# A block with cross-attention, self-attention and routed experts: weights, context and PSUM banks of the first pair of tiles in another order

### Which function is being tuned?

```python
x1 = layernorm(modality1, ln1_g, ln1_b)
x2 = layernorm(modality2, ln2_g, ln2_b)
q = x1 @ Wq + bq
k = x2 @ Wk + bk
v = x2 @ Wv + bv
scores = jnp.einsum('bqe,bke->bqk', q, k) * scaling
attn = jax.nn.softmax(scores, axis=-1)
ctx = jnp.einsum('bqk,bke->bqe', attn, v)
return ctx @ Wo + bo
```

### What was edited?

There are four parts.

- Loads: each slice of wqT now shares a semaphore with the slice of wkT of the same number (`fold(e)` and the joining matmuls wait for both), `ln2_rows` has one of its own, the first x tiles are loaded after slice 0, and context tile 1 is loaded ahead of `left_row`, wvT and wo, which were ahead of it.
- Banks: slice 2 of m2 goes to bank 0 (it was 3), and the joined biases to bank 1 (it was 5). The wait for `sc_nb` ahead of slice 2 is gone, and `join_biases` waits for `r_out` 2.
- TensorE: `probs_T(0)` no longer waits for `bvo`. Behind it, and ahead of `queries_T(1)`, which writes banks 0 and 1, TensorE waits for all three low parts of m2 (`m2_lo`) and for `bvo`; the wait for `m2_lo` in `context_sums` is gone.
- VectorE: the first half of the statistics of context tile 2, `query_second(1)` and `query_shift(1)` come after `context_max(0)`, not ahead of it; within pair 0, the second half of the statistics, `query_stats(2)` and `values_low(2)` come ahead of `probs_scaled(0)`.

```diff
-            sp.dma_start(ln2_rows, t_in["ln2_rows"]).then_inc(qk_in[0], 16)
+            sp.dma_start(ln2_rows, t_in["ln2_rows"]).then_inc(s["ln2_in"], 16)
             for e in range(KC):
                 part = slice(e * P, (e + 1) * P)
                 sp.dma_start(wkT[:, e, :], t_in["wkT"][part, :]).then_inc(qk_in[e], 16)
-                if e == 1:
+                sp.dma_start(wqT[:, e, :], t_in["wqT"][part, :]).then_inc(qk_in[e], 16)
+                if e == 0:
                     sp.dma_start(x_tiles[:, 0:2], x_dram[:, 0:2]).then_inc(s["x_in0"], 16)
-                sp.dma_start(wqT[:, e, :], t_in["wqT"][part, :]).then_inc(qk_in[e + 1], 16)
...
             load_ctxT(1)
+            load_ctx(1)
             sp.dma_start(left_row[0:B, :], t_in["ctx_768"][:, KEYS - 1, :]).then_inc(s["left_in"], 16)
             load_w(wvT, "wvT", s["vo_weights_in"])
             load_w(wo, "wo", s["vo_weights_in"])
-            load_ctx(1)
...
             for e in range(KC):
-                pe.wait_ge(qk_in[e + 1], 32 if e + 1 < KC else 16)
+                pe.wait_ge(qk_in[e], 32)
...
                     if k == 2:
                         roots_spread(0)
                         join_biases()
-                        pe.wait_ge(s["sc_nb"], 2)
                     for e in range(KC):
-                        mm = nc.tensor.matmul(bank[(6, 7, 3)[k]][:, :], wvT[:, e, k * P:(k + 1) * P], wo[:, e, :],
+                        mm = nc.tensor.matmul(bank[(6, 7, 0)[k]][:, :], wvT[:, e, k * P:(k + 1) * P], wo[:, e, :],
...
             def join_biases():
 
                 pe.wait_ge(s["bv_step"], KC + 1)
-                pe.wait_ge(s["left_bias"], 3)
+                pe.wait_ge(s["r_out"], 2)
                 for e in range(KC):
-                    mm = nc.tensor.matmul(bank[5][:, :], bv_total[:, e:e + 1].to_broadcast([P, P]), wo[:, e, :],
+                    mm = nc.tensor.matmul(bank[1][:, :], bv_total[:, e:e + 1].to_broadcast([P, P]), wo[:, e, :],
...
                     pe.wait_ge(s["pT"], 2 * tile + 2)
-                    if tile == 1:
-                        pe.wait_ge(s["m2_lo"], CC)
...
+                probs_T(pair)
                 if pair == 0:
+                    pe.wait_ge(s["m2_lo"], CC)
                     pe.wait_ge(s["bvo"], 1)
-                probs_T(pair)
                 pe.wait_ge(s["r_out"], 2 * pair + 2)
                 if not last:
                     queries_T(pair + 1)
...
+            dve.wait_ge(s["ln2_in"], 16)
             fold(0)
...
             query_stats(1)
-            ctx_stats(2, (0,))
-            query_second(1)
-            query_shift(1)
             for pair in range(PAIRS):
                 if pair:
                     sums_low(pair - 1)
                 context_max(pair)
                 context_left_probs(pair)
                 if pair == 0:
-                    ctx_stats(2, (1,))
+                    query_second(1)
+                    query_shift(1)
+                    ctx_stats(2, (0,))
+                    values_low(0)
                     dve.wait_ge(s["rows_in"], 32)
                     dve.wait_ge(s["bvo_ps"], 1)
                     bo = row("bo")[0:64, :]
-                    nc.vector.tensor_tensor(bo, bank[5][0:64, :], bo, ALU.add).then_inc(s["bvo"], 1)
-                    values_low(0)
-                    values_low(1)
+                    nc.vector.tensor_tensor(bo, bank[1][0:64, :], bo, ALU.add).then_inc(s["bvo"], 1)
...
                                                    ALU.mult, ALU.subtract).then_inc(s["bvo"], 1)
+                    values_low(1)
+                    ctx_stats(2, (1,))
+                    query_stats(2)
+                    values_low(2)
...
                 probs_scaled(pair)
-                if pair == 0:
-                    values_low(2)
-                    query_stats(2)
```

More of the change, by code:

```diff
@@ L66 @@
 ROWS_W = 2 * D + E
-SEMS = """const_in x_in0 x_in1 x_in left_in qk_in0 qk_in1 qk_in2 qk_in3 qk_in4 vo_weights_in self_qk_in self_vo_in
-rows_in cols_in ctxT_in0 ctxT_in1
+SEMS = """const_in x_in0 x_in1 x_in left_in qk_in0 qk_in1 qk_in2 qk_in3 vo_weights_in self_qk_in self_vo_in
+rows_in cols_in ln2_in ctxT_in0 ctxT_in1
 ctx_in0 ctx_in1 ctx_in2 ctx_in3
@@ L92, in program @@
         ctx_in = (s["ctx_in0"], s["ctx_in1"], s["ctx_in2"], s["ctx_in3"])
-        qk_in = (s["qk_in0"], s["qk_in1"], s["qk_in2"], s["qk_in3"], s["qk_in4"])
+        qk_in = (s["qk_in0"], s["qk_in1"], s["qk_in2"], s["qk_in3"])
         ctxT_in = (s["ctxT_in0"], s["ctxT_in1"])
@@ L843, in _ @@
                         act.wait_ge(s["m2_ps"], k + 1)
-                        nc.scalar.activation(m2[:, 0, k, :], bank[(6, 7, 3)[k]][:, :], ACT.Copy, scale=ln2_g_scaled[:, k:k + 1])\
+                        nc.scalar.activation(m2[:, 0, k, :], bank[(6, 7, 0)[k]][:, :], ACT.Copy, scale=ln2_g_scaled[:, k:k + 1])\
                             .then_inc(s["m2_hi"], 1)
@@ L1136, in values_low @@
                 dve.wait_ge(s["m2_hi"], k + 1)
-                nc.vector.scalar_tensor_tensor(m2[:, 1, k, :], bank[(6, 7, 3)[k]][:, :], ln2_g_scaled[:, k:k + 1], m2[:, 0, k, :],
+                nc.vector.scalar_tensor_tensor(m2[:, 1, k, :], bank[(6, 7, 0)[k]][:, :], ln2_g_scaled[:, k:k + 1], m2[:, 0, k, :],
                                                ALU.mult, ALU.subtract).then_inc(s["m2_lo"], 1)
```

### What does the profiler show before the change?

One profiled execution on the slowest core, in us unless ns is written; L12 is line 12 of the kernel. 1 busy time (PEld: TensorE's weight loads), 2 busy tenths in 40 slices (PEclk: granted clock), 3 DMA queues, 4 the chain that ended last, 5 costly groups with the idle time before them and its releaser, 6 DMA issues.

```text
span 564.5 us, 11023 instructions
## 1 busy us (share of the span) xinstructions
PE 485.6 (86%) x3598; PEld 276.2 (49%) x3599; DVE 380.8 (67%) x850; ACT 252.9 (45%) x392; POOL 111.0 (20%) x88
## 2 busy tenths in 40 slices
PE   5979989998898999767505799999999999999992
PEld 2734536645574868453402345444544445444441
DVE  5768897578979898887883666763665637663230
ACT  1404545644478494837201456551634426542130
POOL 1022212114050404003830011121112111121112
PEclk9999899999999999977556799999999999999998
DMA  8997669800049991441785477886674856743222
GB/s 312 402 395 291 224 237 404 333 1 0 1 159 380 380 364 44 150 150 75 262 266 149 129 234 235 231 271 168 201 221 105 264 140 205 223 80 70 56 56 38
DMA packets 56128, 111.56 MB, mean 198 GB/s; under 512 B 25216, under 2 KB 26272, under 8 KB 50976
## 3 DMA queue, kind: packets, MB, share of 16 engines
q1 hardware_dynamic: 25152, 87.64, 43.0%
q10 hardware_dynamic: 26640, 13.73, 10.2%
q0 software_dynamic: 4304, 9.77, 8.1%
HBM read 76.19 MB, written 29.43 MB: 187 GB/s over the span
## 4 chain that ended last, share of the span: by engine, by line
PE 59%; DVE 20%; DMA 6%; issue 5%; POOL 5%; ACT 2%; SPq 2%; ACTq 0%; POOLq 0%; DVEq 0%
PE bank L718 20%; PE bank L736 19%; PE bank L539 5%; PE bank L355 4%; DMA ctx_region<-in_ctx 4%; PE bank L523 3%; POOL routed_rows L1675 3%; DVE small L1083 2%; DVE small L1080 2%; DVE ctx_region L1326 1%; DMA routed_rows<-shared,ints 1%; PE bank L616 1%; POOL small L1610 1%; DVE ctx_region L1328 1%; PE bank L504 1%
## 5 line engine op out<-in xcount | busy, mean ns | idle before, releaser
L718 PE MATMUL bank<-wbuf,ctx_region 128*128 x504 | 115.9, 388 | 6.3 <-issue 5.1
L1460 DVE SCALAR_TENSOR_TENSOR wbuf<-ctx_region,wbuf 128x2048 f32 (+1 forms) x28 | 62.9, 2289 | 32.5 <-ACT wbuf L902 32.5
L1705 POOL DMA_INDIRECT out<-misc,ints x21 | 38.6, 1839 | 229.8 <-ACT misc L983 175.0
L718 PEld LDWEIGHTS bank<-wbuf,ctx_region 128*128 128x128 f16 x504 | 48.8, 100 | 65.6 <-issue 13.1
L902 ACT ACTIVATE wbuf<-ctx_region 128x2048 f32 (+1 forms) x28 | 51.9, 1902 | 29.5 <-issue 29.5
L736 PE MATMUL bank<-wbuf,actT 128*128 x264 | 58.8, 379 | 1.0 <-DVE actT L1570 1.0
L1610 POOL TENSOR_TENSOR small<-small 128x2 f32<-128x2 f32 (+2 forms) x25 | 27.0, 1086 | 163.5 <-DVE small L1056 160.8
L1002 ACT ACTIVATE ctxT_region<-bank 128x512 f32<-128x512 f32 x42 | 25.1, 597 | 67.2 <-PE bank L718 67.2
L736 PE MATMUL bank<-wbuf,xn 128*128 x240 | 53.4, 379 | 0.0
L539 PE MATMUL bank<-ctx_region,wbuf 128*128 128x256 f16 x384 | 43.3, 273 | 3.7 <-DVE ctx_region L1211 3.7
L1564 DVE CAST ctxT_region<-ctxT_region 128x1024 f16<-128x1024 f32 x21 | 14.6, 694 | 42.1 <-ACT ctxT_region L1002 42.1
(11 more groups left out here) (220 smaller groups left out, 777.5 us busy)
## 6 DMA issues: line engine op xcount, KB each, us to landing
ctx_region<-in_experts SPq DMA_DIRECT2D x28, 1024.0 KB
routed_rows<-ctxT_region SPq DMA_DIRECT2D x1, 16900.0 KB, 50.7
ctxT_region<-in_ctxT SPq DMA_DIRECT2D x8, 1542.0 KB, 12.6
ctx_region<-in_ctx SPq DMA_DIRECT2D x8, 1536.0 KB, 9.2
ctx_region<-routed_rows ACTq DMA_DIRECT2D x23, 260.0 KB, 4.1
wbuf<-in_experts SPq DMA_DIRECT2D x4, 1024.0 KB
out<-x ACTq DMA_DIRECT2D x8, 256.0 KB
wbuf<-in_wqT SPq DMA_DIRECT2D x4, 256.0 KB, 5.4
```

What stands on the lines that cost most here:

```text
L718: mm = nc.tensor.matmul(bank[half][:, :], xgT[:, b, x_part, k * P:(k + 1) * P], w16[:, ds(at + (w_part + k * EH + half * 512), 512)], star ...
L1460: nc.vector.scalar_tensor_tensor(w16[:, ds(at + (LOW + n * PIECE), PIECE)], src_[:, piece], W_SCALE, w16[:, ds(at + (HIGH + n * PIECE), PI ...
L1705: nc.gpsimd.indirect_dma_start(out, bass.IndirectOffsetOnAxis(idx[:, slot_no:slot_no + 1].bitcast(U32), axis=0), y_out[:, slot_no, :], Non ...
```

### How long did it take before?

| what | value |
|---|---|
| median of 3 runs | 567.48 us (566.58 to 569.79) |
| profiled execution | 566.58 us, span 564.5 us |
| TensorE busy in the span | 485.6 us, 86% |
| VectorE busy in the span | 380.8 us, 67% |
| 0 to 15 us | TensorE 8.21 us busy, VectorE 8.37 us, DMA 322 GB/s |
| 15 to 45 us | TensorE 25.65 us busy, VectorE 21.47 us, granted clock 0.94, DMA 395 GB/s |
| 45 to 75 us | TensorE 27.68 us busy, VectorE 26.00 us, granted clock 0.94, DMA 245 GB/s |
| 75 to 170 us | TensorE 88.73 us busy, VectorE 75.20 us, granted clock 1.00 |

### What was expected?

VectorE was taken to set the pace in the first 75 us where the change acts. `queries_low(1)` 0.8 us later plus 0.7 us for a slower TensorE made 1.5 us, carried to the end: 569.0 us, range 565.5 to 572.0.

### Did it help?

Slower: a run takes 0.72% more time than it did.

The changed kernel takes 572.83 us (median of 22 runs, 566.88 to 576.36), the kernel before 568.01 us (22 runs, 563.61 to 572.25). The ratio is 1.0072, with a 95% interval of 1.0049 to 1.0094, so about 4.1 us of 568. It leaves out the slow executions, those more than 1.5% above the fastest of their kernel, while the two medians, 4.8 us apart, are those of all.

A forecast was written before the change was run, and what follows sets the result against it.

The forecast's parts named there:

- context_max(0) starts 4.1 us sooner: Joining of m2: without the wait for context tile 1, its second slice ends earlier; `context_max(0)` starts near 42.1, not 46.22 us.
- VectorE gives the gain back: Behind `context_max(0)`: moved work makes 12.7 us 16.3, leaving 0.6 us of gain; last low part of m2 near 57.3 us.
- queries_low(1) is the last that is delayed: Queries of pair 1: `queries_low(1)` can't start before 61.6 us, 0.8 us later; 0.7 us more allowed for slower TensorE.
- almost never idle: VectorE, first 75 us: sets the pace, and from 33.45 us hardly idles until the first result of pair 0.
- The slower clock: TensorE, idle some 7 us ahead of `queries_T(1)`, may run slower for a while; 0.7 us allowed.
- The way named for a faster kernel: `queries_T(1)` early, TensorE keeps its clock: 3 us or so of earlier `context_max(0)` survive, 564.3 us; over 0.5% faster: 0.14.

### Why was the prediction right in direction and too small?

The forecast was 569.0 us (565.5 to 572.0), 1.5 us more than before; measured were 572.83 against 568.01 us, a ratio of 1.0072. The largest chance, 0.60, had gone to a change within 0.5%, and a slowdown of over 0.5% had been given 0.26. So the sign was forecast and the size was not.

**The main cause.** The change has a part that gains and two that lose more. With the new loads alone the kernel took 563.39 us, 0.8% less than before. VectorE's new order puts statistics and query work ahead of scaling the probabilities of pair 0; added to the new loads alone, it gave 571.18 us. Slice 2 of m2 in a bank that the next transposes of queries overwrite makes TensorE wait for m2's last low part; added alone, it gave 568.52 us. Both hold back the first context sums of pair 0, from 10.0 us behind the start of `context_max(0)` (before, and with the new loads alone) to 16.3 with the order, 13.1 with the banks and 17.6 us with both. In all six profiled executions with either part or both, the load of context tile 4, which these sums release, came late too, and VectorE waited 1.04 to 1.92 us for it; in the other two it has no such wait. From the first context sums to the result of pair 0 it is 16.6 to 16.9 us in five of the eight executions, and 18.6 to 18.9 in the three in which TensorE was slow through the sums of the second tile as well (1.64 and 2.79 us). From the first matmul of the result to the end it is 491.0 to 492.6 us in all eight.

The forecast was a sum of three steps for the result of pair 0, which can be laid beside the profiled execution (+7.7 us, 73.08 to 80.75 us):

- *context_max(0) starts 4.1 us sooner.* In this execution it came 0.2 us later (46.22 to 46.40): a miss of 4.3 us, the largest of this execution. The chain of steps was right, but the slices of m2 started at 34.92 us and not near 33.4, as wo landed later (1.5 us), and took 10.20 us, not the 7.4 taken from a slice at 3.7 us (2.8 us). In five other executions with the early context tile these two slices took 7.13 us, and `context_max(0)` started between 42.05 and 43.09 us, where the forecast had it. So the step holds for most executions that were looked at, and failed in that of the changed kernel by wo and by the clock: TensorE's granted clock over its two slices was 0.70, and 1.00 with the new loads alone.
- *VectorE gives the gain back, as work that filled its wait now comes behind `context_max(0)`, and the last low part of m2 is late.* This held. From `context_max(0)` to the statistics of tile 3 it was to take 16.3 us and took 16.8 (46.40 to 63.16); the last low part was to be ready 15.2 us behind `context_max(0)` and was at 15.7.
- *queries_low(1) is the last that is delayed, by 0.8 us, and 0.7 us are allowed for a slower TensorE.* This is the step that failed in the reasoning; it doesn't hang on the one execution. From `context_max(0)` to `queries_low(1)` it took 20.8 us in all three executions with both parts (14.6 before), where the forecast had 19.5: 1.3 us too little, with `queries_T(1)` at 1.97 instead of 1.04 us. And another 1.3 us were lost behind it, from `queries_low(1)` to the result (12.3 us before, 13.6 after). The forecast followed only the queries and put the delay of the context sums at nothing. But these sums were late by 7.8 us (56.19 to 64.01). Most of it is VectorE's new order: `probs_scaled(0)`, from which they read, comes behind the statistics, the work on queries and the last low part of m2, and had made their inputs at 62.6 us (56.1 before). The rest is `queries_T(1)`, which stands ahead of them in TensorE's program. The Trainium skill (TensorE: Matmul & The Clock Gate, Part 2, Step-by-step) says that matmuls stay in program order. The trace agrees: with their inputs there at 62.6 us, the sums started at 64.01, right behind `queries_T(1)`.

The three misses, less the 0.7 us allowed, make 6.2 us (4.3 + 1.3 + 1.3 - 0.7), the whole gap between 7.7 and 1.5 us.

Two things then hang on the sums. The next matmuls for the scores started at 70.62 us though `queries_low(1)` was done at 68.4. And the load of context tile 4 waits for the first sums. This second way ended last in the changed kernel's execution, as the chain of what waited for what shows. Its first line is ScalarE's scaling for the next queries, which had to wait for the query work that was moved behind `context_max(0)`; its last are the statistics of tile 4:

```profile
51.59 1.52 ACT xn L769 x2
...
57.01 1.86 DVE small L1081 x4
...
59.73 1.20 DVE small L1048 x2
...
62.11 1.97 PE bank L366 x8
64.08 1.57 PE bank L496 x2
65.66 2.76 PE bank L501 x16
68.44 6.58 DMA ctx_region<-in_ctx
75.10 1.94 DVE small L1078 x4
```

Before, that tile was there when VectorE wanted it at 67.44 us; now VectorE waits 1.22 us for it, until 75.10. These 7.7 us are the whole delay of the result: behind this point VectorE takes 4.6 us to its last part for the result in both, and TensorE starts the result 1.1 us later. An estimate shows that the step was there to be found: from the 57.3 us at which the forecast had the last low part of m2, the lengths measured here (1.97, 1.64, 2.79 and 6.58 us) put this load at 70.3 us, 2.9 us behind 67.44 and not the 1.5 of the sum.

The forecast also read VectorE as almost never idle from 33.45 us to the result. It was idle for 0.81, 0.45 and 1.91 us in that stretch; the sum doesn't change by it.

**The slower clock** was named with 0.7 us and cost more in the execution of the changed kernel. The windows of the changed kernel (busy time of TensorE, its weight loads, VectorE, ScalarE and GpSimd, then the granted clock, the DMA share and GB/s) over 33 to 42 and 55 to 75 us:

```profile
33.00:42.00 9.00, 7.22 (x16) 3.05 (x14) 6.34 (x30) 0.26 (x1) 2.88 (x3) 0.62 1.03 396
55.00:75.00 20.00, 12.89 (x98) 7.40 (x99) 14.48 (x50) 6.60 (x16) 4.63 (x4) 0.74 0.25 96
```

With the new loads alone, in the same windows:

```profile
33.00:42.00 9.00, 8.32 (x56) 3.86 (x56) 7.47 (x33) 0.64 (x2) 4.36 (x4) 1.00 1.03 397
55.00:75.00 20.00, 17.41 (x209) 10.67 (x209) 17.09 (x64) 8.32 (x22) 4.63 (x4) 1.00 0.79 297
```

Behind TensorE's wait of 7.17 us, `queries_T(1)` and the sums of the first tile took 6.4 us (1.97 + 1.64 + 2.79); with the new loads alone, where no such wait is, 3.45 us (1.04 + 0.91 + 1.50). So behind this wait the clock costs about 3 us against the new loads alone. Against the kernel before it is 1.7 us, as the sums ran partly slow there too (1.04 + 0.91 + 2.73 us). TensorE's granted clock in the changed kernel was 1.00 from 55 to 58 us, 0.52 in the rest of the wait and 0.50 until the sums of the first tile were done at 68.4 us: it fell from 2.4 to 1.2 GHz in the wait.

**The way named for a faster kernel**, that `queries_T(1)` is reached early and TensorE keeps its clock (564.3 us), did not happen in this change. It is nearly what the new loads alone do: 563.39 us.

What stays open: how often the slices of m2 run slow in the changed kernel (one of its executions was profiled), how much of the 9.4 us between the medians the clock takes, and whether the new order of the first loads costs anything. With that order put back the changed kernel took 572.09 us, within the scatter.

### What carries over to other kernels?

Follow every consumer of a delayed instruction in its engine's program order, not only the one whose data it makes: here the forecast followed the transposes of the queries, and the sums behind them and the load that these release ended last. Work that has filled an engine's wait should only move if the wait has gone; when a load comes earlier, look at which engine will wait next, and leave the filler there. And a change of several parts can hold a gain: undo the parts one by one and in pairs, since two parts that delay the same instruction do not add up (7.8 and 5.1 us made 9.4).

### What did the runs show of the hardware?

- TensorE's clock can fall or hold behind the same wait. After a wait of 1.78 us for wo, the two slices took 10.20 us in the changed kernel (granted clock 0.62 between 33 and 42 us) and 7.13 us with the new loads alone (1.00), with the same instructions ahead of them. The Trainium skill (TensorE: Matmul & The Clock Gate, Part 1, What's actually happening) says of the start of a kernel that the number of slow matmuls differs from run to run of one and the same kernel. These two executions, of kernels that are the same up to there on TensorE, differ in such a way behind a wait. A cost of the clock that is read from one execution is thus good to some us only: 3.1 us here.
- Behind longer waits TensorE was slow every time here: in the five executions in which `queries_T(1)` came behind a wait of 3.09 to 7.17 us it took 1.97 us, and 1.04 us in the three in which it did not wait.
- The first loads landed at uneven speed: with the same order of loads, VectorE waited for the first slice of wqT until 5.36 us in one execution and until 6.38 in another, and the first matmul started anywhere from 7.26 to 8.29 us.
